# More constant matmuls on TensorE around the output stage and the feed forward layer of a perceiver block

**Profile.** The page is one execution under the profiler, slowest core; times in us unless marked ns, Lnnn a source line. Parts: engine busy times, 40 slices in busy tenths (PEclk is TensorE's granted clock), DMA queues, the critical chain, the costliest instruction groups (busy, mean ns, idle before and its releaser), DMA issues. The chain is left out here.

```text
span 366.7 us, 7823 instructions; the slowest of 8 cores (361.2 to 366.7 us)
## 1 busy us (share of the span) xinstructions
PE 315.3 (86%) x2993; PEld 206.1 (56%) x2994; DVE 241.8 (66%) x594; ACT 198.1 (54%) x409; POOL 148.1 (40%) x252
## 2 busy tenths in 40 slices
PE   0999899999999999989896889998998766599465
PEld 0434675555565556648585667776676552477322
DVE  0645218596666888540599679999799695056875
ACT  1356656777796984461269647874264440324052
POOL 6633970246712123140347445688532000457201
PEclk9999999999999999999998799999998999579965
DMA  7998800240000004100007951020310022000000
GB/s 150 338 311 261 251 29 1 77 169 0 2 0 1 3 0 152 77 1 2 2 25 200 301 213 37 26 61 4 73 46 0 0 60 52 8 3 4 0 3 29
DMA packets 21582, 27.20 MB, mean 74 GB/s; under 512 B 10152, under 2 KB 18600, under 8 KB 19880
## 3 DMA queue, kind: packets, MB, share of 16 engines
q1 hardware_dynamic: 21016, 26.63, 24.1%
q10 hardware_dynamic: 528, 0.07, 0.1%
HBM read 24.64 MB, written 2.03 MB: 73 GB/s over the span
## 5 line engine op out<-in xcount | busy, mean ns | idle before, releaser
L433 PE MATMUL xa_wide<-xa_wk,xa_ctxT 128*128 128x512 f32 x128 | 64.2, 630 | 8.7 <-DMA xa_wk<-in_L_xattn_Wk 8.4
L521 ACT ACTIVATE xa_sq<-xa_wide 128x1024 f32<-128x1024 f32 (+1 forms) x38 | 38.7, 1022 | 25.4 <-PE xa_wide L433 24.3
L589 DVE TENSOR_REDUCE xa_ssk<-xa_sq 128x8 f32<-128x1024 f32 x32 | 38.8, 1213 | 4.6 <-ACT xa_sq L521 4.6
L433 PEld LDWEIGHTS xa_wide<-xa_wk,xa_ctxT 128*128 128x128 f32 x128 | 23.2, 199 | 30.2 <-issue 27.9
L1210 PE MATMUL da_banks<-da_xnT,da_wvg 128*128 128x256 f32 x128 | 31.8, 397 | 7.0 <-ACT dw_wq L1473 5.1
L1210 PEld LDWEIGHTS da_banks<-da_xnT,da_wvg 128*128 128x128 f32 x128 | 24.1, 197 | 12.3 <-ACT dw_wq L1473 5.8
L621 DVE CUSTOM_DVE_ANT_0 xa_ssb<-xa_scores,xa_rkb 128x257 f32<-128x257 f32 x32 | 13.6, 424 | 23.0 <-issue 16.2
L1170 POOL TENSOR_TENSOR da_pairs<-da_pairs,dw_wq 128x512 f32<-128x512 f32 x8 | 10.1, 1267 | 46.0 <-ACT da_pairs L1481 46.0
L1521 DVE SCALAR_TENSOR_TENSOR da_kq<-da_banks,dw_taps,da_kq 128x240 f32<-128x240 f32 (+2 forms) x68 | 26.3, 455 | 0.0
L1543 DVE TENSOR_TENSOR da_prod<-da_banks,da_E 128x512 f32<-128x512 f32 x32 | 20.7, 683 | 6.9 <-PE da_banks L1235 6.5
L1014 POOL TENSOR_TENSOR da_pairs<-da_prod 128x256 f32<-128x256 f32 x32 | 22.7, 729 | 5.8 <-DVE da_prod L1543 5.6
(11 more groups left out here) (276 smaller groups left out, 706.0 us busy)
## 6 DMA issues: line engine op xcount, KB each, us to landing
dw_wk<-in_L_xattn_Wq SPq DMA_DIRECT2D x1, 2048.0 KB, 14.0
xa_wo<-in_L_xattn_Wo SPq DMA_DIRECT2D x1, 2048.0 KB, 24.8
dw_wq<-in_L_attn_Wq SPq DMA_DIRECT2D x1, 2048.0 KB, 10.7
dw_wk<-in_L_attn_Wk SPq DMA_DIRECT2D x1, 2048.0 KB, 8.9
da_wo<-in_L_attn_Wo SPq DMA_DIRECT2D x1, 2048.0 KB, 12.9
da_wvg<-in_L_attn_Wv SPq DMA_DIRECT2D x1, 2048.0 KB, 19.4
da_wvg<-in_L_attn_Wg SPq DMA_DIRECT2D x1, 2048.0 KB, 21.1
dw_wk<-in_L_ffn_w_T SPq DMA_DIRECT2D x2, 704.0 KB, 7.3
```

Of the source, the lines that this page charges most:

```text
L433: mm = pe.matmul(out, ctxT[:, use[1], i * P:(i + 1) * P], wk[:, cols], start=True, stop=True)
L521: act.activation(sq[0:rows, n % 2, :], values, ACT.Square).then_inc(s_sq, 1)
L589: dve.tensor_reduce(dst[:, 8 * half:8 * half + 8], sq[0:rows, n % 2, :].rearrange("p (h d) -> p h d", d=DH), AX.X, ALU.add).then_inc(s_red, 1)
```

**Starting point.**

| what | value |
|---|---|
| time, median of 3 runs (lowest to highest) | 372.71 us (371.51 to 373.47) |
| the profiled execution: its own time / span of its slowest core (2) | 368.46 us / 366.7 us |
| spans of the 8 cores | 361.2 to 366.7 us |
| PE / PEld busy | 315.3 us (86%) / 206.1 us (56%) |
| DVE / ACT / POOL busy | 241.8 us (66%) / 198.1 us (54%) / 148.1 us (40%) |
| mean granted TensorE clock of the cores | 0.948 to 0.952 |

**Task.**

```python
x = x + xattn(layernorm(x), ctx, ...)
x = x + attn(layernorm(x), ...)
x = x + ffn(layernorm(x), w1, w2, w3)

def attn(hs, ...):
    # q, k, v by projection, short convolution and silu
    def step(S, inp):
        S = S * exp(gt)
        err = einsum('bhk,bhkv->bhv', kt, S)
        S = S + kt * (beta * (vt - err))
        return S, einsum('bhk,bhkv->bhv', qt, S)
    y = o * silu(gate)
    y = y * rsqrt(mean(y * y, -1) + EPS) * norm_w
    return y @ Wo

def bitlinear(x, w):
    xn = rmsnorm(x)
    xq = act_quant(xn)        # 127 levels, scale from the row's largest
    wq = weight_quant(w)      # -1, 0, 1 times mean(abs(w))
    return xq @ wq.T
ffn = bitlinear(silu(bitlinear(x, w1)) * bitlinear(x, w2), w3)
```

**Modification.** Three runs of matmuls whose operands are constants at that point, and whose results are not read: 44 in place of 26 in the wait for the mixing matrices; 22 at the start of TensorE's work in the feed forward block, ahead of its first transposes; and 12 between its gate and up products and the transposes of the hidden layer. The last ones go into the bank that held the second half of tile 0's up product, so TensorE first waits until VectorE has read it (`s_hid` at 2). Each is 128 x 128 by 128 x 512 in bf16.

```diff
--- before
+++ after
@@ in delta_attention
     SLOTS = 4
-    WARM = 26
+    WARM = 44
@@ in feed_forward, block.tensor
+            def constants_past(bank, count):
+
+                for _ in range(count):
+                    pe.matmul(bank, identb[:, :], w12T[:, 0, 0, 0:512], start=True, stop=True)
+
+            constants_past(bank(1, UP + 1), 22)
             for i in range(NT):
                 inputs(i)
             for i in range(NT):
                 gate_up(i)
+            pe.wait_ge(s_hid, 2)
+            constants_past(bank(0, UP + 1), 12)
             for i in range(NT):
                 hidden(i, 0)
                 hidden(i, 1)
```

**Forecast.** The prediction took the kernel there as a chain of waits through all engines, with TensorE's granted clock setting its part. Gains of 2.0 + 0.9 + 0.5 = 3.4 us gave 369.3 us, range 366.8 to 372.2.

**After the run.** Change in run time: -0.5%.

The changed kernel takes 369.73 us (median of 13 runs, 368.41 to 371.15) against 371.51 us for the kernel before in the same set of runs (13 runs, 369.43 to 373.47). The ratio is 0.995, with a 95% interval of 0.9926 to 0.9975: about 1.8 us (0.48%) faster, between 0.9 and 2.7 us.

The account below looks back on a forecast made before the run.

Parts of the forecast that it names:

- the output steps: After the mixing wait: 18 more constants keep the clock up for a step or two before it falls again; 2.0 us.
- the gate and up products: Feed forward block: 16 products halve from 4.88 us after 22 constants, but VectorE, ScalarE and GpSimd also pace; 0.9 us.
- the hidden stage: Feed forward block: 12 constants (2.7 us) fit ahead of the hidden transposes; clock may fall before the last products; 0.5 us.
- The full value of that stretch: Clock held at 1.00: products with bd save 1.3 us in three steps, first product with Wo 1.9 us; 3.2 us.
- The way to a slower time: Feed forward block: 22 low-clock constants take 9.8 us against 5.7 idle; about 375 us; unlikely, slower by over 0.5% 0.05.

**Why the gain was about half of the forecast.**

The change lets constants run on TensorE in three idle stretches, so that the granted clock is still high when real work comes. It made the kernel 1.8 us faster (ratio 0.995, 0.9926 to 0.9975). The forecast was 3.4 us faster: 2.0 from the output steps, 0.9 from the gate and up products, 0.5 from the hidden stage. The sum was too large by 1.6 us, most of it in the term of the output steps. That the forecast time of 369.3 us is so near the measured 369.73 is luck: it was counted down from 372.71 us, the median of three runs, and the kernel before took 371.51 us in the 13 runs of the comparison. The gain of 0.48% also falls just short of the half per cent to which the forecast gave a chance of 0.76; the interval of 0.25 to 0.74% holds both sides.

- **The main cause of the measured gain is the feed forward block.** Its constants alone, without the longer run in the mixing wait, lowered the mean span of the cores by 1.2 us, and on every core the block took 19.1 to 19.4 us in place of 20.2. The 22 constants ahead of the first transposes do most of it: with only these the block took 19.5 us. They just fit: the block's own work starts 0.84 us behind the last product with `Wo`, they take 4.9 us, and the first transposes start 5.7 us behind that product, as before. The 16 gate and up products then take 2.56 us in place of 4.88. Of these 2.3 us, 0.7 reach the hidden transposes, which wait for VectorE; 0.1 us more come from faster input transposes. The forecast of 0.9 us for this part was near the measured 0.8.
- **The 44 constants let the clock fall later, in work where a late fall is worth little.** They fill the wait but for 0.4 to 1.6 us, as forecast, and delay nothing: from the first constant to the first product with the mixing matrices it is 10.4 us in the mean, with 26 constants as with 44. The first of these products took 0.69 us in place of 1.13. But these first output steps have small products with 0.8 to 1.3 us of idle time between them, and PE was busy for 1.33 of 3.40 us there (core 5 of the changed kernel); then the level fell to 0.50 on each of the 24 cores traced with 44 constants and no filling. It came back 11.2 us behind the first product in the mean, as with 26 constants. In between lies the first product with `Wo` (8 matmuls), the dearest item of the stretch, and it still took 3.4 to 3.8 us. Three of these 24 cores had a second one at half speed and took 31.7 to 31.8 us for the stretch; with 26 constants one of 24 did, and took 32.3 us. The 44 alone gave a ratio of 0.9987 (0.9965 to 1.001) and a mean span 0.7 us lower.
- **The step that failed** is the size of this term. The forecast expected the clock to fall again after a step or two, and still credited the change with 2.0 of the 3.2 us that it gave to a clock held at 1.00. Of these 3.2 us, 1.9 were the product with `Wo`, which comes behind such a fall; by its own rows only one or two times 0.44 us were left. Measured, the way from the first product to the first with `Wo` fell by 0.4 us (6.9 to 6.5), and the rest of the stretch by nothing (23.1 us with 26 constants, 23.3 with 44).
- **The thin steps are the cause of the fall.** With 3, 5 and 5 more constants in the idle time of the first three steps, the clock stayed at 1.00, the first product with `Wo` took 1.97 us, and the stretch 27.4 us on all eight cores; the kernel took 0.9923 (0.9897 to 0.9948) of the time before. Whether the idle time counts or the kind of the small products isn't separated.
- **The full value of that stretch was too high as well.** At high clock throughout it is 2.3 to 2.6 us (to 27.4, from 29.7 in the first profile of before or 30.0 over the three kernels with 26), not 3.2. The forecast added 0.44 us for each of three products; from the first product to the first with `Wo` the way shrank from 6.9 to 6.3 us, 0.6 in place of 1.3. Of the products only the first one's saving lies on the path, and shorter sums give the rest: the sums behind the second product start 1.97 us behind it at either level, since they wait for ScalarE.
- **The hidden stage** was sized at 0.5 us and gave 0.1 to 0.2. The 12 constants end 1.94 us ahead of the hidden transposes, the clock fell 0.4 to 1.8 us behind the first of them, and the last products ran at half speed (1.57 us for six). With 20 they took 1.1 us in two groups, and the stage 4.5 us in place of 5.2 to 5.4.
- **The way to a slower time**, 22 constants at the low clock that delay the first transposes by 4.1 us, did not come: they took 4.7 to 4.9 us on all cores of all runs.

The Trainium skill, page "TensorE: Matmul & The Clock Gate", Part 1 on the clock gate, says that the throttled state is the default and activity releases it, and that the point of the change varies from run to run. The traces agree on both: behind 5.68 us of idle time the first input transposes of the kernel before took 0.39 us where they take 0.29 at the high level, and in one execution of the changed kernel the level came back between 9.4 and 15.8 us behind the first product with the mixing matrices, from core to core. A long gap wasn't needed for a fall: no gap in the first steps was longer than 1.3 us, and the level fell.

What stays open is where some 0.3 of the 0.7 us of the longer run come from: the spans show them, while the stretches in the traces scatter by more than that from core to core. It is also open why the low spell ended some 4 us later on four of the 48 cores.

**What to carry to other kernels.**

Constants in a wait pay if the work behind them holds the clock, or if they are carried on through it. Here the work began with small products and idle time between them; the longer run in the wait was worth 0.4 us on the path, and 13 constants more in that idle time over 2 us. So ask of a higher clock which item it has to reach: the dear one was the product with `Wo`, 6.5 us behind the first small product. Count the idle time left between the last constant and the next real work: with 0.2 us the level held on eight of eight cores, with 1.9 us it fell before the last products on all but one of 24. And read from the timeline how much of a faster product lies on the path before crediting it: here 0.7 of 2.3 us, and the saving of one small product out of three.

**What was not expected of the hardware.**

- A clock that has fallen does not come back at once under full load: on core 3 of the changed kernel PE had no idle time from 321.14 us on, and the product with `Wo` that began at 326.45 us still took 3.78 us where it takes 1.99 at the high level, so about 9 us of work without a gap were done at the low one.
- In the first output steps the level fell on all 24 cores traced with 44 constants, on core 5 of the changed kernel behind a stretch in which PE was busy for 1.33 of 3.40 us with small products. With the idle time filled by 8 constants PE was busy for 3.72 of 4.00 us in that place, and the level stayed at 1.00 on all eight cores.
- In the profiled execution of the changed kernel all eight cores had a granted clock of 0.81 for 11 to 15 us early in the span, under PE that was busy for 10.75 of 10.90 us on core 5. No other trace of these kernels shows it, though PE was as busy there; what brought it is open.
